# Storing the first batch's score stacks straight into SBUF, and reordering the end of the preparation

## The diff under test

The Q and K parts of the first batch are no longer stored in DRAM and loaded again: each staging tile (128 partitions of 512 values) is stored by the same number of DMAs straight into the stacks, 16 partitions of 8 rows each. In the general branch the first stacks are saved to DRAM first, to be loaded again later. The stacks stand elsewhere in SBUF, and the raw weights now share their place with V of the last batch, whose ones are set later by GpSimd. The banks of the preparation are shifted by four, N of the last Q is made before the second V tile of the last batch, and the sum of the check (CHECK_2) follows that tile and not the last one; the first two score units are issued at the same place, the third just after it.

```diff
--- before.py
+++ after.py
@@ -142,13 +142,14 @@
 ...
+        k_stack = sb("k_stack", [P, HEADS // 2, NK], F32R, one)
+        q_stack = sb("q_stack", [P, HEADS // 2, NQ], F32R, one)
+        zero_t = sb("zero_t", [P, 4 * D], F32, one)
+        v_sb = [sb(f"v{n}", [P, KT, HEADS, DH + 1], F32, one) for n in range(B - 1)]
         raw = ExitStack()
         w_raw = sb("w_raw", [P, 4, 512], F32, raw)
         raw.close()
-        k_stack = sb("k_stack", [P, HEADS // 2, NK], F32R, one)
-        q_stack = sb("q_stack", [P, HEADS // 2, NQ], F32R, one)
-        zero_t = sb("zero_t", [P, 4 * D], F32, one)
-        v_sb = [sb(f"v{n}", [P, KT, HEADS, DH + 1], F32, one) for n in range(B)]
+        v_sb.append(sb(f"v{B - 1}", [P, KT, HEADS, DH + 1], F32, one))
 
 
         qkv = ExitStack()
@@ -297,6 +298,7 @@
         heads_zero = sem("heads_zero")
         heads_set = sem("heads_set")
         consts_set = sem("consts_set")
+        last_ones = sem("last_ones")
         sums_set = sem("sums_set")
         sums_done = sem("sums_done")
         w_split = sem("w_split")
@@ -319,6 +321,7 @@
         post_done = sem("post_done")
         post_read = sem("post_read")
         slow_stack = sem("slow_stack")
+        slow_saved = sem("slow_saved")
         slow_scores = sem("slow_scores")
         slow_first = sem("slow_first")
         slow_step = sem("slow_step")
@@ -400,13 +403,13 @@
                          (n, TX, 0), (n, V, 2), (n, TX, 1), (n, V, 3)]
             else:
                 PREP += [(n, K, 2), (n, K, 3), (n, N, 0), (n, Q, 0), (n, Q, 1), (n, N, 1),
-                         (n, V, 0), (n, V, 1), (n, N, 2), (n, V, 2), (n, V, 3)]
+                         (n, V, 0), (n, N, 2), (n, V, 1), (n, V, 2), (n, V, 3)]
         FILLS = len(PREP)
         STATS_AT = (V, 2)
         STAGED = [(n, kind, j) for n, kind, j in PREP if kind in (Q, K)]
         STAGES = len(STAGED)
         BY_ACT = (TX, TC, Q, K)
-        CHECK_1, CHECK_2, SQUARE_W = (B - 1, N, 2), (B - 1, V, 3), 3
+        CHECK_1, CHECK_2, SQUARE_W = (B - 1, N, 2), (B - 1, V, 1), 3
 
         def acts(f):
 
@@ -424,12 +427,14 @@
             return sum(tiles_of(k) for k, (kind, _) in enumerate(CHUNKS) if kind != S and k % 2 == i and k < before_chunk)
 
         def prep_bank(f):
-            f %= 8
+            f = (f + 4) % 8
             return sc[f // 2][:, f % 2, :] if f < 6 else pv[:, :] if f == 6 else mb[:, :]
 
         def last_in(u):
 
-            return max(f for f in range(FILLS) if f % 8 // 2 == u)
+            return max(f for f in range(FILLS) if (f + 4) % 8 // 2 == u)
+
+        bias_bank = sc[1][:, 1, :]
 
         def norm_staged(n, which):
 
@@ -490,7 +495,7 @@
 
         def stacks(b):
 
-            return FIRST_STACK + STACK * b
+            return STACK * b
 
         def post_slot(b, s):
 
@@ -554,7 +559,7 @@
 
                 n, kind, j = STAGED[s]
                 m, half = (j, 0) if kind == Q else (j % 2, j // 2)
-                rows, first = (q_rows, q_first) if kind == Q else (k_rows, k_first)
+                rows, stack = (q_rows, q_stack) if kind == Q else (k_rows, k_stack)
                 cols = slice(half * 512, half * 512 + 512)
                 for part in range(2):
                     if part == 0:
@@ -567,7 +572,8 @@
                         continue
                     for blk, parts in enumerate(PASSES):
                         if parts[kind == Q] == part:
-                            sp.dma_start(first[m, blk].rearrange("d q n -> (d q) n")[:, cols],
+                            at_row = 64 * m + DH * blk
+                            sp.dma_start(stack[at_row:at_row + DH, :, cols].bitcast(F32),
                                          src).then_inc(stage_out[s % DEEP], 16)
 
             def stack_loads(n, h, done):
@@ -592,25 +598,18 @@
                 load_stacks(n, h, stack_in[h])
 
 
-            written = max(norm_staged(0, 2)) + 1
-            first = stack_loads(0, 0, stack_in[0]) + stack_loads(0, 1, stack_in[1])
             for s in range(STAGES):
                 write_rows(s)
-                if s == written + 1:
-                    sp.wait_ge(w_split, 4)
-                    for i in range(DEEP):
-                        sp.wait_ge(stage_out[i], outs(i, written))
-                if s > written:
-                    for _ in range(min(3, len(first))):
-                        load(*first.pop(0))
-            for one_load in first:
-                load(*one_load)
             for i in range(DEEP):
                 sp.wait_ge(stage_out[i], outs(i, STAGES))
             sp.wait_ge(flag_done, 1)
             load(nw_bc[:, :], norm_w.rearrange("(a n) -> a n", a=1).to_broadcast([P, D]), loaded_nw)
             held = sp.value_load(flag[0:1, 0:1], min_val=0, max_val=CHECKS)
             with sp.If(held < CHECKS):
+                for h in range(2):
+                    for src, dst, _ in stack_loads(0, h, slow_stack):
+                        sp.dma_start(dst, src).then_inc(slow_saved, 16)
+                sp.wait_ge(slow_saved, 2 * FIRST_STACK)
                 pair = 0
                 for n in range(B):
                     for g in range(GROUPS):
@@ -819,7 +818,7 @@
             step(nc.gpsimd.iota(iota_s[:, :], pattern=[[1, LISTED]], base=0, channel_multiplier=0,
                                 allow_small_or_imprecise_dtypes=True))
             step(nc.gpsimd.iota(normed[:, :, D].bitcast(I32), pattern=[[P, T]], base=0, channel_multiplier=1))
-            for v in v_sb:
+            for v in v_sb[0:B - 1]:
                 step(nc.gpsimd.memset(v[:, :, :, DH:DH + 1], 1.0))
             pool.nop().then_inc(consts_set, 1)
             for n in range(B):
@@ -828,6 +827,10 @@
                     twice(1)
                 if n + 2 < B:
                     twice(n + 2)
+                if n == 1:
+                    pool.wait_ge(w_split, 4)
+                    pool.wait_ge(sums_done, 2)
+                    nc.gpsimd.memset(v_sb[B - 1][:, :, :, DH:DH + 1], 1.0).then_inc(last_ones, 1)
 
             pool.wait_ge(flag_done, 1)
             pool.wait_ge(tanh_done, 1)
@@ -1325,13 +1328,15 @@
                 if (n, kind, j) == (0, K, 0):
                     dve.wait_ge(b1_read, 1)
                     nb = HM * (E + 1)
-                    step(v.tensor_copy(b1_all[:, :, :], pv[:, 2 * KD:2 * KD + nb].rearrange("p (s m) -> p s m", s=E + 1)))
-                    step(v.tensor_copy(qk_col[:, :], pv[:, 0:2 * KD]))
-                    v.tensor_copy(rw_t[:, :, :], pv[:, P:P + KD * E].rearrange("p (k e) -> p k e", k=KD)
+                    step(v.tensor_copy(b1_all[:, :, :], bias_bank[:, 2 * KD:2 * KD + nb].rearrange("p (s m) -> p s m", s=E + 1)))
+                    step(v.tensor_copy(qk_col[:, :], bias_bank[:, 0:2 * KD]))
+                    v.tensor_copy(rw_t[:, :, :], bias_bank[:, P:P + KD * E].rearrange("p (k e) -> p k e", k=KD)
                                   ).then_inc(b1_read, 1)
                     ln_x_stats(0)
                 if (n, kind, j) == (0, V, 0):
                     dve.wait_ge(loaded_small, 80)
+                if (n, kind, j) == (B - 1, V, 0):
+                    dve.wait_ge(sums_done, 2)
                 if (n, kind, j) in SPLIT_AT:
                     i, w = SPLIT_AT[n, kind, j]
                     if i == W_O:
@@ -1795,10 +1800,18 @@
                 pair = (b * GROUPS + g) * 2 + i
                 return 1 + pair * (1 + 5 * KT - 1) + 1 + 5 * (kt - 1) + 1
 
+            def first_stacks():
+
+                written = max(norm_staged(0, 2)) + 1
+                for i in range(DEEP):
+                    pe.wait_ge(stage_out[i], outs(i, written))
+
             def pair_scores(u, done):
                 w, i = u // 2, u % 2
                 b, g, kt = w // WS, w % WS // KT, w % KT
-                if kt == 0:
+                if u == 0:
+                    first_stacks()
+                if kt == 0 and b:
                     pe.wait_ge(stack_in[g // 2], stacks(b))
                 if u < 3:
                     pe.wait_ge(dve_read, last_in(u) + 1)
@@ -1831,21 +1844,25 @@
             pe.wait_ge(loaded_bias, 80)
             pe.wait_ge(bias_sorted, 1)
             nrows = HM * (E + 1) + 2 * KD
-            nc.tensor.transpose(pv[:, 0:nrows], bias_rows[0:nrows, :], ident[0:nrows, 0:nrows])
+            nc.tensor.transpose(bias_bank[:, 0:nrows], bias_rows[0:nrows, :], ident[0:nrows, 0:nrows])
             for k in range(KD):
-                last = nc.tensor.transpose(pv[:, P + k * E:P + (k + 1) * E], rw_rows[:, k * P:(k + 1) * P], ident[0:E, 0:E])
+                last = nc.tensor.transpose(bias_bank[:, P + k * E:P + (k + 1) * E], rw_rows[:, k * P:(k + 1) * P], ident[0:E, 0:E])
             last.then_inc(b1_read, 1)
 
             for f in range(4, FILLS):
-                if f == 6:
+                if f == 7:
                     pe.wait_ge(b1_read, 2)
+                if PREP[f] == (B - 1, V, 3):
+                    pe.wait_ge(checks_done, 2)
                 prep(f)
```

(8 more changed lines are left out.)

## What the kernel has to compute

```python
def xattn(query, key_value, Wq, bq, Wk, bk, Wv, bv, Wo, bo):
    q = (query @ Wq + bq).reshape(B, Nq, H, D).transpose(0, 2, 1, 3)
    k = (key_value @ Wk + bk).reshape(B, Nkv, H, D).transpose(0, 2, 1, 3)
    v = (key_value @ Wv + bv).reshape(B, Nkv, H, D).transpose(0, 2, 1, 3)
    attn = jnp.clip(jnp.einsum('bhqd,bhkd->bhqk', q, k) * scale, -CLAMP, CLAMP)
    attn = jax.nn.softmax(attn, axis=-1)
    attn = jnp.where(jnp.any(jnp.isnan(attn)), 1.0 / Nkv, attn)
    return jnp.einsum('bhqk,bhkd->bqhd', attn, v).reshape(B, Nq, Cq) @ Wo + bo

x = x + jnp.tanh(g_xattn[0]) * xattn(layernorm(x), ctx_768, ...)
x = x + jnp.tanh(g_ffn[0]) * moe(layernorm(x), ...)   # RMS norm, shared expert, top 2 of 8 experts
```

## Baseline

| what | before |
|---|---|
| time, median of 3 runs | 670.02 us (668.54 to 672.7) |
| the profiled execution | 669.65 us, its span 667.9 us |
| busy: TensorE, ScalarE, VectorE, GpSimd | 637.2, 529.4, 414.4, 152.2 us |
| flag written | 86.75 us into the span |
| first exponential of the attention | 87.85 us |

### Profiler output for the unedited kernel

How to read it: one execution, slowest core, us unless ns; L and a number is a source line. 1 busy time by engine, 2 the same in 40 slices (tenths; PEclk the granted TensorE clock), 3 DMA queues, 4 the chain that set the end, 5 groups by cost and what they waited for, 6 DMA issues and landing times.

```text
span 667.9 us, 13111 instructions
## 1 busy us (share of the span) xinstructions
PE 637.2 (95%) x4733; PEld 453.3 (68%) x4733; DVE 414.4 (62%) x764; ACT 529.4 (79%) x852; POOL 152.2 (23%) x177
## 2 busy tenths in 40 slices
PE   5889989999999999999989989999999999999995
PEld 4778722223333333333489989999999999999995
DVE  5978720103434243434768857888887888888776
ACT  4576769999999899999764369688889979888850
POOL 4734360000403110410150400241213212224100
PEclk9899979999999999999989999999999999999998
DMA  7999910948399774943020798777878787795184
GB/s 199 344 314 286 365 44 1 119 62 104 73 199 201 129 94 50 127 86 121 11 62 1 174 261 278 245 238 227 265 236 275 247 279 246 247 267 178 41 269 131
DMA packets 75221, 118.52 MB, mean 177 GB/s; under 512 B 10933, under 2 KB 55945, under 8 KB 73993
## 3 DMA queue, kind: packets, MB, share of 16 engines
q1 hardware_dynamic: 66640, 102.38, 57.0%
q0 software_dynamic: 4416, 13.13, 7.1%
q10 hardware_dynamic: 4088, 2.05, 1.5%
HBM read 86.01 MB, written 31.52 MB: 176 GB/s over the span
## 4 chain that ended last, share of the span: by engine, by line
PE 50%; DVE 15%; ACT 14%; DMA 8%; issue 8%; POOL 2%; SPq 1%; ACTq 0%; POOLq 0%; DVEq 0%
PE pv L1824 19%; PE sc L1790 14%; PE sc L1695 6%; ACT h_f L1018 3%; ACT h_p L1021 3%; ACT w_p L972 3%; DVE w_p L1415 3%; DVE h_p L1546 3%; PE sc L1950 3%; PE pv L1950 2%; ACT w_p L978 2%; DVE x_sb L1602 2%; PE mb L1695 2%; DMA slot_x<-second,dest 1%; DMA b_sb<-in_L_ffn_eb 1%
## 5 line engine op out<-in xcount | busy, mean ns | idle before, releaser
L988 ACT ACTIVATE prob<-sc 128x1024 f32<-128x1024 f32 x172 | 169.1, 1179 | 11.3 <-PE sc L1790 11.3
L1018 ACT ACTIVATE h_f<-sc,b_sb 128x256 f32<-128x256 f32 (+1 forms) x232 | 94.3, 483 | 68.5 <-issue 22.6
L1695 PE MATMUL sc<-xt_p,w_p 128*128 128x256 f32 x1104 | 141.7, 285 | 2.4 <-issue 1.0
L1695 PEld LDWEIGHTS sc<-xt_p,w_p 128*128 128x128 f32 x1104 | 134.4, 192 | 5.5 <-DVE xt_p L1077 4.1
L1790 PEld LDWEIGHTS sc<-q_stack,k_stack 48*128 48x128 f32 x512 | 45.4, 186 | 113.8 <-ACT prob L988 63.2
L1790 PE MATMUL sc<-q_stack,k_stack 48*128 48x512 f32 x512 | 106.9, 477 | 2.6 <-ACT prob L988 1.8
L860 POOL DMA_INDIRECT y_tok<-y_sb,y_row x36 | 57.9, 1607 | 197.1 <-DVE y_sb L1566 192.6
L1021 ACT ACTIVATE h_p<-sc,b_sb 128x256 fp32r<-128x256 f32 (+1 forms) x232 | 95.6, 501 | 0.0
L1546 DVE TENSOR_TENSOR h_p<-h_f,h_p 128x512 fp32r<-128x512 f32 x104 | 70.5, 687 | 36.3 <-ACT h_p L1021 36.2
L1824 PE MATMUL pv<-prob,v 128*17 128x512 f32 x688 | 92.1, 609 | 0.2
L988 ACT ACTIVATE clip<-sc 128x1024 f32<-128x1024 f32 x84 | 88.0, 1183 | 1.7 <-PE sc L1790 1.7
(11 more groups left out here) (271 smaller groups left out, 677.3 us busy)
## 6 DMA issues: line engine op xcount, KB each, us to landing
w_raw<-in_L_ffn_ew SPq DMA_DIRECT2D x42, 1024.0 KB, 6.4
k_stack<-k_rows SPq DMA_DIRECT2D x36, 256.0 KB, 11.1
k_rows<-stage_p SPq DMA_DIRECT2D x24, 256.0 KB, 4.4
q_stack<-q_rows SPq DMA_DIRECT2D x36, 128.0 KB, 11.7
y_tok<-zero_t POOLq DMA_DIRECT2D x8, 512.0 KB, 22.5
w_raw<-in_L_ffn_sw SPq DMA_DIRECT2D x4, 1024.0 KB, 7.9
y_all<-y_tok SPq DMA_DIRECT2D x8, 512.0 KB, 8.7
x_in<-slot_x SPq DMA_DIRECT2D x15, 257.0 KB, 2.7
```

Of the source, the lines that this page charges most:

```text
L988: nc.scalar.activation(prob_3[w % 3][u % 2][:, :, :], sc[u % 3][:, :, :], ACT.Exp, scale=SCALE).then_inc(exp_done, 1)
L1018: last = nc.scalar.activation(copy[:, m % len(ms), :], src[:, m % len(ms), :], ACT.Relu, bias=b1_sb[s % 3][:, m:m + 1])
L1695: last = mm(dst, lhs(a, k), rhs(b, k), start=(i == 0), stop=(i == len(todo) - 1))
```

## Forecast, written ahead of the run

It placed the effect in the preparation before the flag at 86.9 us, with stores into 16 partitions delaying ScalarE's staging: plus 11 us, less 3 us of gains, on 670 gives 678 us, range 664 to 686.

## Measured

Slower: a run takes 1.7% more time than it did.

The changed kernel takes 680.77 us (median of 10 runs, 677.68 to 683.62) against 669.4 us of the kernel before (10 runs, 666.88 to 672.7): a ratio of 1.0166, interval 1.0141 to 1.0192, so it is slower by 1.7%. Its profiled execution took 678.2 us, with a span of 676.4 us.

A forecast was written before the change was run, and what follows sets the result against it.

The forecast's parts named there:

- 117 GB/s: Preparation: rate of later stack loads into 16 partitions each, taken for the direct stores if the 16 partitions are the limit.
- 6.6 us for a stage of 768 KB: Preparation: time for one staging stage's direct stores if the 16 destination partitions are the limit.
- a milder case: Preparation: if stores to alternating partition groups overlap, ScalarE's staging delay is a few us; no separate chance given.
- the activation at 40.86 us: ScalarE's staging: the store it waited for would come near 57 us, a delay of up to 16 us, partly won back.
- the term of 11 us: Preparation: middle figure added to the sum for slow direct stores delaying ScalarE's staging, before 3 us of gains.
- the wait of 0.98 us at 80.12 us: ScalarE's staging: should vanish as first-batch loads no longer delay SyncE's queue, a gain of 1.0 us.
- The flag ahead of the last two V tiles: End of preparation: the flag no longer stands behind these tiles on VectorE, a gain of 1.2 us.
- The clock after the first exponential: TensorE, 90 to 96 us: V tiles left to do may shrink the stretch at clock 0.50, gaining 0 to 1.5 us.
- a way to the other side: 117 GB/s belongs to reading DRAM in few long rows; both staging waits go, giving 666 us; no separate chance given.

## Afterwards

### Why the prediction was right

**The main cause.** The kernel became slower because each direct store of the first batch's Q and K lands in only 16 partitions of SBUF. Two runs show it. With the same stores, same bytes and same queue, sent to 128 partitions instead, the kernel took 666.06 us, against 680.77 us for the changed kernel and 668.65 to 669.4 us for the one before. With the new order kept and the stacks put back through DRAM it took 665.72 us. With 32 partitions it took 673.55 us, in between.

**How the loss reaches the end.** ScalarE may fill a staging tile again only when the stores out of it have landed, and there are five tiles. With slow stores ScalarE waits at the eighth, ninth and tenth use: 2.66, 4.79 and 5.80 us in the changed kernel, 13.25 us in sum, where the kernel before has one wait of 1.20 us. In the last of them, from 48 to 54 us, TensorE is busy for 0.39 us and VectorE for 0.75 us. The first exponential of the attention comes 11.64 us later, and in the two profiled executions 8.5 us of that are left at the end. The medians are further apart, 11.4 us: the profiled execution of the changed kernel, 678.2 us, is among its fastest.

**The rate was read from the right rows.** The prediction took 117 GB/s from the loads of later stacks, which also land in 16 partitions, and made 6.6 us for a stage of 768 KB. The three stages that ScalarE waited for landed 6.06 and 7.07 us apart (it went on at 41.23, 47.29 and 54.36 us). That the two figures meet is in part luck. From 28 to 34 us, with little else on the engines, the direct stores went at 168 GB/s, by which a stage takes 4.7 us; from 44 to 52 us the packets of a context load on ScalarE's queue took 31.4% of the engines' time beside them, and the prediction had not counted that load. The Trainium skill ("SBUF — State Buffer", the section on the DMA port swizzle) says that a transfer's rate depends on how many of 16 ports its partitions reach. By its table 16 neighbouring partitions reach 4 and 32 reach 8. An estimate from its figure of 435 GB/s for 16 ports is 109 and 218 GB/s. The trace is near these for the stack loads, 117 GB/s, and for the stores to 32 partitions, 212 GB/s. The stores to 16 partitions, at 168 and 207 GB/s in one window, are faster than the estimate for one such transfer. The prediction had also named a milder case, that stores to alternating groups of partitions overlap and the loss is a few us: the rate is above 117 GB/s, but the loss stayed large.

**The delay at the wait.** It was forecast that the activation at 40.86 us would come near 57 us, up to 16 us later, and 11 us were put into the sum for it, ahead of the gains. It came at 54.36 us, 13.50 us later, of which 1.22 us were there before the first wait. From the medians the narrow destination cost 14.7 us (680.77 against 666.06 with 128 partitions). So the term of 11 us was too small by 2.5 to 3.7 us.

**The gains.** The prediction took off 3 us for three of them. One was the wait of 0.98 us at 80.12 us, put down to stack loads among the stores on SyncE's queue: it is gone from the trace. The medians do not show a gain from the missing loads: with direct stores to 128 partitions the kernel took 666.06 us, with the round trip through DRAM in the same order 665.72 us. The flag ahead of the last two V tiles was priced at 1.2 us: from VectorE's last low part to the first exponential it is now 5.24 us (94.25 to 99.49) and was 6.43 us (81.42 to 87.85), a gain of 1.19 us. All four kernels with the new order have 5.24 us there, and the one with the direct stores in the old order has 6.43. The clock after the first exponential was priced at 0 to 1.5 us: with the clock at 1.00 instead of 0.64 in those 6 us, the first 29 us of attention became 1.75 us shorter. Part of this is luck. The prediction gave as the reason that TensorE has two V tiles to make while ScalarE starts, but with the same order and the same tiles the clock was 0.72 with stores to 128 partitions and 0.78 with the round trip, and the stretch took 28.40 us in both, against 27.27 and 27.28 us in the two kernels that stayed at 1.00. So about 0.6 us go with the order, and 1.1 us with a clock that the order does not secure. The three come to 3.9 us in the trace. In a kernel without the direct stores the same order was worth 2.9 us (665.72 against 668.65).

**What did not hold.** The prediction had a way to the other side: that reading DRAM in few long rows, and not the destination, explains the 117 GB/s. It would have given 666 us. With the destination widened to 128 partitions the time was 666.06 us, which shows that the destination was the limit, and that the gains of the change without it are 2.6 to 3.3 us, near the 3 us of the sum. The sum of 678 us was 2.8 us short of the measured 680.77 us, inside the range of 664 to 686; what was short is the term for the slow stores.

**What stays open.** Why 32 partitions relieved the waits only by half (7.6 us of 13.25), and raised the rate in one window little above that of 16, was not settled. In that run the packets of the context load of 768 KB took 65.4% of the engines' time from 36 to 42 us and SyncE's queue with the stack stores 40.2%, so the last wait there is not a wait for stack stores alone. The number of partitions and the rows that each receives changed together in all these runs (16 with 8, 32 with 4, 128 with 1), so the two are not told apart. Nor is it known why the four kernels of the experiments and the changed one are 0.7 to 2.1 us behind the kernel before at the first staging activation of Q, before any wait for a store.

### What to carry to other kernels

Before a round trip through DRAM is replaced by a store from SBUF to SBUF, count the partitions of the destination and not only the bytes that are saved: here loads of 4.7 MB went away, and the kernel still lost 11 us, since the stores to 16 partitions went at about half the rate of the same stores to 128. The scores cannot read the layout over 128 partitions, so it prices the loss and is no way to keep the direct stores; the fastest of the kernels whose scores read the right rows is the one with the new order and the round trip (665.72 us). A load or a store already in the trace that has the same destination shape is a good first price. A slow transfer that nothing waits for directly still counts where a small ring of staging tiles waits for it to land.

### What had not been expected of the hardware

The slow stores held up another queue. A context load of 768 KB, issued by ScalarE, landed after 5.6 us in the kernel before, and after 23.9 us in the changed one. DMA issues of the changed kernel from 26 to 36 us:

```profile
ctx_raw<-in_ctx ACTq DMA_DIRECT2D x1, 768.0 KB, 23.9
```

and of the kernel before from 26 to 34 us:

```profile
ctx_raw<-in_ctx ACTq DMA_DIRECT2D x1, 768.0 KB, 5.6
```

It goes with the destination of the stores: the same load landed after 13.1 us beside stores to 32 partitions and after 5.5 us beside stores to 128. The Trainium skill ("DMA: Bandwidth & Descriptors", back-pressure in remote DMA) says, of transfers between cores, that stalled writes stall the other queues of the same engine too. The delays here, within one core, agree with that; no run shows where in the engines they arise.

The DMA share reads the same in both cases, 1.05 before and 1.11 after from 36 to 42 us. It tells that the engines hold packets, not that they move data: only the GB/s beside it, 383 against 199, shows the difference.
